# Output projection 0, layer norm 1, feed-forward 1 and attention 1 as one program, with the norm in halves

### Which function is being tuned?

```python
x = L0_attn_hidden_states                      # (1, 1024, 256)
xn = layernorm(x)
s = L0_attn(xn)                                # 16 heads of 128; ends with merged(1024, 2048) @ Wo + bo
g = silu(L0_ffn(xn))                           # 32 experts, top 4
x = x + s * g
xn = layernorm(x)
s = L1_attn(xn)                                # 32 heads of 64 in 8 groups of 4 with one key/value head, causal
g = silu(L1_ffn(xn))                           # xn @ W.T + top 2 of 8 low-rank experts (rank 16)
x = x + s * g

def L1_ffn(x):
    base = einsum('btd,od->bto', x, weight)
    w_dense = top-2 softmax weights of x @ router_w.T, renormalised, zero elsewhere
    Ax = einsum('nd,erd->ner', x, lora_A)
    return base + einsum('ner,ne,eor->no', Ax, w_dense, lora_B) * 2.0
```

### What does the change do?

The blocks `out0`, `ln1`, `r1` and the feed-forward block are gone; what they did stands in the block of attention 1, in new functions `begin` of each engine that take the place of step -1. The projection's 8 tiles come first. Layer norm 1 is made for tiles 0 to 3 and then for tiles 4 to 7; the A product, the router's logits and the projections of group 0 follow each half. The experts' selection runs on VectorE between the pieces of the fill, and the feed-forward's products stand between the maxima of heads 0 and 1. Its buffers are the later probability tile PT and ROWS; `WO0` moves to the start of the memory that QH takes later. The loads are issued at the start of the new block in another order, TensorE and VectorE wait for the rotary tables before their first work there, and the three memsets move from VectorE to GpSimd. Two helpers that are shown only by name below (`logits`, `choose` with `weigh`) hold the same instructions as `route` before.

```diff
--- before.py
+++ after.py
...
         sb0 = allocator(layer0)
+        WO0 = sb0("WO0", [P, H0, D])
         TAB = sb0("TAB", [P, T, QKV])
-        WO0 = sb0("WO0", [P, H0, D])
...
-        output("out0", CTXT, [WO0[:, c, :] for c in range(H0)], False)
         attention0.close()
         layer0.close()
         sb1 = allocator(ctx)
+        QH = sb1("QH", [P, HPG, S], FR)
         XNT = sb1("XNT", [P, KT, S])
...
-        layer1_ffn = ctx.enter_context(ExitStack())
-        sbf = allocator(layer1_ffn)
-        XN1 = sbf("XN1", [P, T, D])
-        LG1 = sbf("LG1", [P, 7, T * E1])
-        F1 = sbf("F1", [P, KT * D + KT * P + D])
-        layer_norm("ln1", XN1, XNT, False)
-        route("r1", None, XNT, LG1, E0 + 1, E1, TOP1, False)
...
-                pe.wait_ge(f_axw, 2)
-                for t in range(T):
-                    ge(pe, f_silu, t - 3)
-                    for k in range(KT):
-                        nc.tensor.matmul(PS[:, 4 + t % 4, 0:D], XNT[:, k, t * P:(t + 1) * P],
-                                         F1[:, k * D:(k + 1) * D], start=(k == 0), stop=False)
-                    nc.tensor.matmul(PS[:, 4 + t % 4, 0:D], AXW[:, t // 4, (t % 4) * P:(t % 4 + 1) * P],
-                                     F1[:, KT * D + KT * P:], start=False, stop=True).then_inc(f_sum, 1)
...
-        layer1_ffn.close()
-        QH = sb1("QH", [P, HPG, S], FR)
...
+        F1 = ROWS
+        XN1 = PT[:, 0:T * D].rearrange("p (t d) -> p t d", t=T)
+        WT1 = PT[0:E1, 0:S]
+        LG1 = PT[:, T * D:T * D + 7 * T * E1].rearrange("p (i n) -> p i n", i=7)
+        W16 = PT[:, 20 * P:28 * P].rearrange("p (j n) -> p j n", j=2)
+        AXW = PT[:, 28 * P:36 * P].rearrange("p (j n) -> p j n", j=2)
...
+                load_group(sp, 0, 0)
+                sp.dma_start(C1T, din["cos1"].rearrange("(t p) d -> p t d", p=P)).then_inc(t1_loaded, 16)
+                sp.dma_start(S1T, din["sin1"].rearrange("(t p) d -> p t d", p=P)).then_inc(t1_loaded, 16)
+                sp.dma_start(F1[:, 0:KT * D].rearrange("p (k n) -> p k n", k=KT),
+                             din["f1_w_t"].rearrange("(k p) n -> p k n", p=P)).then_inc(f1_loaded, 16)
+                sp.dma_start(F1[:, KT * D:KT * D + KT * P].rearrange("p (k n) -> p k n", k=KT),
+                             din["f1_a_t"].rearrange("(k p) n -> p k n", p=P)).then_inc(f1_loaded, 16)
+                sp.dma_start(F1[:, KT * D + KT * P:], din["f1_b"]).then_inc(f1_loaded, 16)
+                sp.wait_ge(x_new, T)
+                sp.dma_start(BOB[:], din["bo1"].partition_broadcast(P)).then_inc(bo1_loaded, 16)
                 for i in (-1, 0):
...
+                        pe.wait_ge(f_silu, T)
...
+                def out_tile(t):
+                    ge(pe, used_o, t - 1)
+                    for c in range(H0):
+                        ins = nc.tensor.matmul(PS[:, B_OUT + t % 2, 0:D], CTXT[:, c, t * P:(t + 1) * P], WO0[:, c, :],
+                                               start=(c == 0), stop=(c == H0 - 1))
+                    ins.then_inc(summed_o, 1)
+                def turn_xn(u):
+                    pe.wait_ge(xn_ready, 2 * u + 2)
+                    ge(pe, xn_copied, u - 1)
+                    for t in (2 * u, 2 * u + 1):
+                        for k in range(KT):
+                            at = (t % 2 * KT + k) * P
+                            ins = nc.tensor.transpose(PS[:, B_XT + u % 2, at:at + P],
+                                                      XN1[:, t, k * P:(k + 1) * P], ID[:])
+                    ins.then_inc(xn_turned, 1)
+                def logits(t):
...
+                def ax(j):
+                    pe.wait_ge(f1_loaded, 48)
+                    pe.wait_ge(xn_copied, 2 * j + 2)
+                    pe.wait_ge(used_o, T - 1 + j)
+                    for k in range(KT):
+                        ins = nc.tensor.matmul(PS[:, B_M + j, :], F1[:, KT * D + k * P:KT * D + (k + 1) * P],
+                                               XNT[:, k, j * 512:(j + 1) * 512], start=(k == 0), stop=(k == KT - 1))
+                    ins.then_inc(f_ax, 1)
+                def turn_weights():
+                    pe.wait_ge(r_ready, 1)
+                    pe.wait_ge(biased, T)
+                    for t in range(T):
+                        ins = nc.tensor.transpose(PS[0:E1, B_W[t // NT], (t % NT) * P:(t % NT + 1) * P],
+                                                  LG1[:, 5, t * E1:(t + 1) * E1], ID[:])
+                    ins.then_inc(r_turned, 1)
+                def widen():
+                    pe.wait_ge(r_copied, 2)
+                    for j in range(2):
+                        nc.tensor.matmul(PS[:, B_W[j], :], SEL1[:], WT1[:, j * 512:(j + 1) * 512],
+                                         start=True, stop=True).then_inc(f_wide, 1)
+                def ffn_bank(t):
+                    return PS[:, B_F + t % 4 // 2, (t % 2) * D:(t % 2 + 1) * D]
+                def ffn_base(t):
+                    pe.wait_ge(xn_copied, NT)
+                    ge(pe, f_silu, t // 2 * 2 - 2)
+                    for k in range(KT):
+                        nc.tensor.matmul(ffn_bank(t), XNT[:, k, t * P:(t + 1) * P], F1[:, k * D:(k + 1) * D],
+                                         start=(k == 0 and t % 2 == 0), stop=False)
+                def ffn_experts(t):
+                    pe.wait_ge(f_axw, t // NT + 1)
+                    nc.tensor.matmul(ffn_bank(t), AXW[:, t // NT, (t % NT) * P:(t % NT + 1) * P],
+                                     F1[:, KT * D + KT * P:], start=False, stop=(t % 2 == 1)).then_inc(f_sum, 1)
+                def begin():
+                    pe.wait_ge(t1_loaded, 32)
+                    for t in range(T):
+                        out_tile(t)
+                        if t == 4:
+                            turn_xn(0)
+                            turn_xn(1)
+                        if t in (5, 6):
+                            for u in (2 * (t - 5), 2 * (t - 5) + 1):
+                                pe.wait_ge(xn_copied, u // 2 + 1)
+                                project(0, 0, u)
+                    turn_k(0, 0)
+                    ax(0)
+                    for t in range(NT):
+                        logits(t)
+                    turn_xn(2)
+                    turn_xn(3)
+                    for t in range(NT, T):
+                        pe.wait_ge(xn_copied, t // 2 + 1)
+                        project(0, 0, t)
+                        if t == 5:
+                            turn_q(0, 0, PJ_HH - HPG, 0, 0, PJ_HH)
+                    for t in range(NT, T):
+                        logits(t)
+                    ax(1)
+                    turn_k(0, 1)
+                    turn_q(0, 0, PJ_HH - HPG, 0, 1, PJ_HH)
+                    for t in range(NT):
+                        ffn_base(t)
+                    for c in range(NC1):
+                        if c < 2:
+                            pe.wait_ge(f_ax_copied, c + 1)
+                        maxima(0, 0, 0, 0, c)
+                        if c == NT:
+                            turn_weights()
+                        if c == 2 * NT:
+                            widen()
+                        if c in SLOT_Q[2]:
+                            turn_q(1, 0, 2 - HPG, 1, SLOT_Q[2].index(c), 2)
+                    for c in range(NC1):
+                        maxima(1, 1, 0, 0, c)
+                        if c == SLOT_MT:
+                            turn_maxima(0, 0)
+                        if c < T:
+                            if c >= NT:
+                                ffn_base(c)
+                            ffn_experts(c)
+                        if c in SLOT_Q[3]:
+                            turn_q(2, 0, 3 - HPG, 2, SLOT_Q[3].index(c), 3)
                 def step(i, p):
                     for hh in range(HPG):
@@ -1351,8 +1431,8 @@
                             h, k, s, g = head_at(i, p, hh, HEADS_Q)
                             if c in SLOT_Q[hh] and real(h, NHEAD):
                                 turn_q(h, g, n, k, SLOT_Q[hh].index(c), hh)
-                for i in (-1, 0):
-                    step(i, i % 2)
+                begin()
+                step(0, 0)
...
+                def out_tile(t):
+                    y = ROT1[:, T - 2 + t % 2, 0:D]
+                    dve.wait_ge(summed_o, t + 1)
+                    v.tensor_tensor(y, PS[:, B_OUT + t % 2, 0:D], BOB[:], ALU.add).then_inc(used_o, 1)
+                    dve.wait_ge(used_o, t + 1)
+                    out_link(v.tensor_tensor(y, y, G[:, t, :], ALU.mult))
+                    v.tensor_tensor(X[:, t, :], X[:, t, :], y, ALU.add).then_inc(x_new, 1)
+                    dve.wait_ge(x_new, t + 1)
+                    ln_link(v.bn_stats(ST6[:, t, :], X[:, t, :]))
+                    ln_link(v.bn_aggr(MV[:, t, :], ST6[:, t, :]))
+                def normalise(b):
+                    r = slice(NT * b, NT * b + NT)
```

(196 more changed lines are left out.)

### What did one profiled run look like?

The page is one execution under the profiler, slowest core; times in us unless marked ns, Lnnn a source line. Parts: engine busy times, 40 slices in busy tenths (PEclk is TensorE's granted clock), DMA queues, the critical chain, the costliest instruction groups (busy, mean ns, idle before and its releaser), DMA issues. The chain is left out here.

```text
span 1563.3 us, 25727 instructions
## 1 busy us (share of the span) xinstructions
PE 1412.2 (90%) x7427; PEld 1078.9 (69%) x7427; DVE 988.5 (63%) x2222; ACT 660.3 (42%) x1776; POOL 450.4 (29%) x1078
## 2 busy tenths in 40 slices
PE   4799998799999999988966899999999999999979
PEld 4578888688888888877844555555556555656557
DVE  5545554688888888883234676767676767676311
ACT  2223332455555555552011445454546463636400
POOL 2222230555444455540003132222232323231100
PEclk9889999999999999999958799999999999999989
DMA  5633420100001000000010001010101010101000
GB/s 177 166 89 97 141 56 15 31 17 18 28 15 30 15 30 15 15 1 1 0 46 0 16 15 57 16 30 15 30 10 33 8 35 8 36 8 48 15 21 21
DMA packets 48613, 55.69 MB, mean 36 GB/s; under 512 B 17705, under 2 KB 43265, under 8 KB 48545
## 3 DMA queue, kind: packets, MB, share of 16 engines
q1 hardware_dynamic: 48544, 54.91, 12.3%
HBM read 53.32 MB, written 1.31 MB: 35 GB/s over the span
## 5 line engine op out<-in xcount | busy, mean ns | idle before, releaser
L1287 PE MATMUL PS<-PT,V 128*65 128x512 f32 (+3 forms) x768 | 290.5, 487 | 5.2 <-ACT ROWS L1494 2.9
L1484 ACT ACTIVATE PT<-PS 128x512 f32<-128x512 f32 (+3 forms) x384 | 185.6, 490 | 257.7 <-PE PS L1251 254.7
L1372 DVE TENSOR_REDUCE MN<-PS 128x1 f32<-128x512 f32 (+3 forms) x384 | 209.1, 553 | 132.0 <-PE PS L1268 88.0
L1249 PE MATMUL PS<-QH,KHL 128*128 128x512 f32 (+3 forms) x384 | 203.1, 529 | 0.0
L1571 POOL TENSOR_SCALAR_AFFINE_SELECT PT<-PT 128x128 f32<-128x128 f32 x256 | 87.0, 347 | 351.7 <-ACT PT L1484 351.3
L1287 PEld LDWEIGHTS PS<-PT,V 128*65 128x65 f32 x768 | 95.1, 139 | 81.3 <-issue 52.4
L1265 PE MATMUL PS<-KHL,QH 128*128 128x512 f32 (+3 forms) x384 | 138.0, 363 | 4.9 <-DVE MN L1372 4.8
L914 ACT ACTIVATE PB<-PS,MX 128x256 f32<-128x256 f32 x128 | 60.9, 476 | 185.2 <-DVE MX L837 184.4
L1251 PE MATMUL PS<-QL,KH 65*128 65x512 f32 (+3 forms) x384 | 133.4, 348 | 0.0
L1300 PE MATMUL PS<-WR,XNT 128*128 128x384 f32 x256 | 98.2, 511 | 9.0 <-POOL BR L1549 5.4
L722 PE MATMUL PS<-WRH,XH 128*128 128x384 f32 x256 | 97.9, 382 | 5.1 <-DVE WRL L807 4.3
(11 more groups left out here) (228 smaller groups left out, 3453.0 us busy)
## 6 DMA issues: line engine op xcount, KB each, us to landing
WR<-in_w SPq DMA_DIRECT2D x24, 384.0 KB, 3.4
ROWS<-reciprocals SPq DMA_DIRECT2D x32, 256.0 KB, 3.4
BIG<-routing_weights SPq DMA_DIRECT2D x16, 384.0 KB, 5.3
BR<-in_b SPq DMA_DIRECT2D x24, 192.0 KB, 3.4
BIG<-routing_weights SPq DMA_DIRECT2D x16, 256.0 KB, 4.7
BIG<-in_gate_t SPq DMA_DIRECT2D x8, 384.0 KB, 5.4
BIG<-in_up_t SPq DMA_DIRECT2D x8, 384.0 KB, 6.0
BIG<-in_down_t SPq DMA_DIRECT2D x8, 384.0 KB, 6.4
```

Source lines behind the costliest of these rows:

```text
L1249: nc.tensor.matmul(bank, KHL[:, p, j * P:(j + 1) * P], QH[:, hh, first:first + w], start=True, stop=False)
L1287: ins = nc.tensor.matmul(PS[0:HD1 + 1, B_O, first - half * 512:512], V1[:, p, j, :], PT[:, at:at + w], start=(j == 0), stop=end)
L1372: v.tensor_reduce(dst, PS[:, B_M + c % 2, 0:w], AX, ALU.max, negate=True).then_inc(m_reduced, 1)
L1484: nc.scalar.activation(PT[:, at:at + w], PS[:, B_ST + c % 3, 0:w], ACT.Exp).then_inc(expd, 1)
```

### What were the times without the change?

| | |
|---|---|
| device time, median of 3 runs | 1559.78 us (1556.54 to 1561.77) |
| profiled execution | 1565.01 us, its span 1563.3 us |
| TensorE matmuls (PE) | busy 1412.2 us, 90% of the span |
| VectorE (DVE) | 988.5 us, 63% |
| ScalarE (ACT) | 660.3 us, 42% |
| GpSimd (POOL) | 450.4 us, 29% |

### What was predicted before the run?

TensorE was taken to bound the kernel only in part, the rest being waits that also lower the clock. 56.2 + 45.5 + 8 + 3 + 9 = 122 us against 154.1 gave about 32 us less: 1526 us, 1514 to 1538.

### Faster or slower?

New time over old: 0.9819, so faster.

The changed kernel takes 1531.84 us, median of 4 runs (1529.87 to 1535.13), against 1558.85 us before in the same session (1556.54 to 1561.77). The ratio is 0.9819, with a 95% interval of 0.9801 to 0.9837: about 28 us less.

The account below looks back on a forecast made before the run.

Parts of the forecast that it names:

- the term that it had too small: Norm, routing, feed-forward and attention's fill: TensorE's work in these two stretches, at full clock, takes about 45.5 us.
- idle time also slows the work behind it: Two stretches behind the output projection: waits also keep the clock down, at granted clocks of 0.65 and 0.72.
- about 9 us of waits remain besides the tables: Second half's norm behind tile 7, key split behind the selection, 12 reductions a head on VectorE: some 9 us of waits.
- waiting for the rotary tables costs about 8 us, and a slow start 3 more: Ahead of TensorE's first output tile: about 8 us of waiting, then about 3 us more on tiles behind from dropped clock.
- waits that hide each other: Up to attention 1's first scores: waits hidden by each other may give a few us beyond the 32 us gain.
- The way to the other side: Output projection after the wait, and long chains of small waits: half clock adds some 50 us, near 1575; chance slower 0.02.

### Why was the prediction right, and the term that it had too small?

**The main cause.** The kernel is 28 us faster (ratio 0.9819, 0.9801 to 0.9837) because the new order gives TensorE something to do while VectorE normalises, selects and reduces. Between attention 0's last product and attention 1's first scores, 153.0 us became 124.4: 15.8 us of TensorE's idle time went, and the same products took 12.8 us less while the granted clock rose from 0.80 to 0.92 on average. The order makes the difference: the same single program with the old order inside took 1557.95 us (ratio 0.9992, 0.9980 to 1.0004). With router, selection and feed-forward put inside the fill of attention 1 but the norm whole it took 1544.80 us, with the norm in halves too 1531.84 us. So each of these two steps is worth about 13 us (17.7 and 11.3 us in their traces). Joining the programs gave nothing on balance, because the wait for the rotary tables that came with it cost about 10.5 us there (8.99 us of waiting instead of 1.05, and 58.06 us for the output tiles instead of 55.49); what joining would save without that wait, about 10 us by this estimate, was not measured with the old order.

**That idle time also slows the work behind it: right, and smaller than thought.** With the order of before and useless products in its idle time, 21.6 us of them, the kernel became faster, ratio 0.9955 (0.9939 to 0.9971), 5 us by the medians and 7 by the ratio, against the 10 expected. Its real products took 110.9 us in the stretch instead of 119.6. The Trainium skill says in "TensorE: Matmul & The Clock Gate", section "Loop structure matters more than you think", that the loop nest decides whether TensorE keeps its full clock, and that products should follow each other with the evacuations beside them. The traces agree: the A product (the normed tokens times the experts' lora_A) ran in 6.58 and 5.70 us for 8 instructions in the two traces of before, and in 1.88 and 1.96 us for 4 in the changed kernel, where it stands among other products.

**That about 9 us of waits remain besides the tables: right.** TensorE is idle for 17.6 us in the stretch, 8.6 of them at the tables, which leaves 8.9. Most of it stands where the prediction had put it: at the norm's second half (1.8 us), at the split of the keys (2.6 us) and at the reductions to maxima with the step behind them (2.1 and 1.0 us).

**That waiting for the rotary tables costs about 8 us, and a slow start 3 more: right.** The trace has 8.62 us of waiting and 36.85 us for the first five output tiles. With the wait taken from TensorE (VectorE waits for the tables just before its first rotary product) it became 1.06 us, the five tiles took 34.77 us, and the kernel 1523.26 us, 8.6 us less than the changed one (7.6 by the ratios). The slow start was 2.1 us and not 3. The Trainium skill states it as a rule, "DMA: Bandwidth & Descriptors", section "Rules for kernel authors": issue the transfer early, compute, and wait for its semaphore late. In the changed kernel the first instruction that uses the tables starts at 778.60 us, 47 us behind the end of the wait: it issued them early, and waited before the work that doesn't need them; the 8.6 us are what the wait at the wrong end cost.

**The step that was off: all of the work besides the output projection at full clock, 45.5 us.** It measured 48.8 us (106.82 us busy in the stretch, less 36.85 and 3 times 7.07 us for the output tiles). The amount of work was right: busy time times granted clock gives 44.5 us for it in the changed kernel too (an estimate from three windows, of which this work has 5.5 us busy in the first, taken at full clock, 16.84 at 0.92 and 26.38 at 0.89). What failed is the assumption that none of it would run slow afterwards. The slow products stand behind the waits that are left: 5.30 us for the 16 feed-forward products behind the wait of 2.60 us for the keys, 3.51 us for 8 products of a projection behind the norm's 1.83 us, where the next 8 took 2.75. That these waits are the cause is argued and not shown; no run removes them.

With the slow start about 1 us shorter than summed and the wait for the tables 0.6 us longer, the stretch came out 2.7 us above the sum. The rest of the miss lies elsewhere. The forecast had 154.1 us there and 121.7 behind the change, 32 us of gain; a second trace of before has 153.0, and the changed kernel 124.4, which is 28.6. The prediction also took off some 2 us more for waits that hide each other, and the remaining waits were as long as it had summed them. These 2 us, 1.1 us on the side of before and 2.7 us behind the change all point the same way, and the time, 1531.84 us, lies 6 us above the forecast of 1526 and within its range of 1514 to 1538.

**The way to the other side did not come.** The prediction's strongest rival was a kernel near 1575 us, with half clock through the whole output projection behind the wait. Only the first tiles were slow, 2.1 us in all against the run in which TensorE doesn't wait for the tables.

### What carries over to other kernels?

When TensorE idles between short pieces of work and its granted clock is low there, the idle time costs more than itself. Here 19.8 us of it, filled with useless products, gave 8.6 us of the real products' time back, and the whole change took away 15.8 us of idle and 12.8 us of busy time. But don't count all products at full clock afterwards as long as waits are left between them: the forecast lost 3 us by that. Merging programs can bring a wait that eats what it saves: with the old order inside it gave a ratio of 0.9992. When stages are joined, look at every wait that came along for the old stage as a whole, and put it at the first use: one such line was worth about 8 us here.

### What did the runs show of the hardware that wasn't expected?

- The maxima of heads 0 and 1 in the old order, 20 us with TensorE busy for 15.6 to 16.6 us of them, ran at a granted clock of 0.50 to 0.61 in four traces. One of them, at 0.59, is the run with filler products in the idle time ahead of them. With the feed-forward's products between them the last 30 us ran at 0.89 in the changed kernel and with the norm whole, and at 0.83 without the wait for the tables. So a stretch that looks busy in the profile can still be slow, and its granted clock has to be read beside it. Why this one is slow stays open.
- The clock of one and the same kernel differs from one execution to another: the router's 32 products took 6.97 us in one trace of before and 4.23 us in the other, with the same wait of 0.73 us ahead of them. Gains of a few microseconds are not to be read from one trace each.

```profile
792.37 6.97 PE L265 MATMUL PS<-RWT,XNT 128*128 128x8 f32 x32 [0.73 <-PEq L154]
789.14 4.23 PE L267 MATMUL PS<-RWT,XNT 128*128 128x8 f32 x32 [0.73 <-PEq L156]
```
